# Attention block, 16 images on one core: the next x is loaded and measured one stage earlier

## The chip, the cores and the metric

The kernel runs on one core of a Trainium2 chip. The metric is the device time of one execution in microseconds (us). Matrix products run on TensorE (PE in the profile), elementwise work on VectorE (DVE) and ScalarE (ACT). SyncE (SP) issues most of the transfers, ScalarE's own queue (ACTq) issues the load of x.

## What is computed

The input x is 16 images (batches) of 512 channels by 1024 positions, fp32. The reference, cut to what matters:

```python
hn = _group_norm(x, gamma, beta)                      # 32 groups of 16 channels
qkv = jnp.einsum('bchw,oc->bohw', hn, qkv_w) + qkv_b[None, :, None, None]
q, k, v = jnp.split(qkv, 3, axis=1)                   # each (b, n, c) after a transpose, n = 1024
attn = jax.nn.softmax(jnp.einsum('bnc,bmc->bnm', q, k) * scale, axis=-1)
out = jnp.einsum('bnm,bmc->bnc', attn, v)
out = jnp.einsum('bchw,oc->bohw', out, proj_w) + proj_b[None, :, None, None]
return x + out
```

## The kernel before

The weights are folded ahead of the loop: A = Wq^T Wk (held as `ah`, `al`) and B = Wv^T Wp^T (`bh`, `bl`). With the normalised x called X, the scores are X^T A X and the output is the softmax times (X^T B), plus x. Every fp32 operand is split into a high and a low fp16 part, and every product is three matmuls (high by high, high by low, low by high). The products with A and with X are done on 2x2 blocks with seven block products in place of eight, so sums of blocks are formed first: `e_sum` forms E1 to E4 of X in place in `xs`, `t_sum` those of the left operand.

Each engine runs its own list of instructions, written by hand, one list per batch, in `one(...)`; semaphores tie the lists together. PE's list for batch b has four stages, which this text names:

- **score stage** (`s_stage`): 28 block products of 6 matmuls. Four rounds t = 0..3 of five products, then four M1 products, then four M4 products. The last four wait for `c22_done`, which `s_c22` on DVE raises when it has emptied the PSUM bank.
- **value stage** (`u_stage`): 8 tiles of 12 matmuls, X^T B. ACT's `u_high` and DVE's `u_low` empty each tile.
- **left stage** (`t_stage`): 14 block products for the left operand of batch b+1. The first four wait for `u_evac` (that is `u_low`), the other ten begin when `t_sow` on DVE has raised `t_seed`.
- **output stage** (`o_stage`): 8 tiles of 24 matmuls with the transposed probabilities `pt`. DVE's `weigh` empties them, SP stores them.

Between them the vector engines do, for batch b, the softmax: `row_max` (DVE, 8 tiles of 1024), `row_bias`, `exps` (ACT), `inverse` (DVE), `p_high` (ACT, the fp16 high part into `pq[i % 2]`), `p_low` (DVE, the low part), and then SP's `turn`, a DMA transpose of `pq` into `pt`. There are two `pq` buffers, so `p_high(b, i)` waits until the transpose of tile i-2 has landed. For batch b+1 they do: the load of x into the one buffer `xs` (`load_x`), its statistics (`stats`, `norm_a`, `norm_b`, `norm_c`, with two tiny matmuls `group_means` and `group_vars` on PE), `x_norm`, `x_high` (ACT), `x_low`, `key_bias`, `e_sum`, `e_low` (DVE), `e_high` (ACT), and later `t_q3`, `t_f`, `t_base`, `t_high` (ACT), `t_sow`, `t_low`, `t_sum` (DVE). `xs` holds in turn x, its block sums and the left operand in fp32, so it is free for the next load only when the seventh `t_low` is done (`tl_done`). The order of each list sets everything; there is no planner. In the score stage of before ACT issues the load and DVE measures x at its start; `x_low` 2 and 3, `key_bias` and `e_sum` come in the value stage. Batches 1 to 14 run in a loop of two batches per turn (`batches`), batches 0 and 15 are written out.

Of the kernel before, what the change touches and what calls it, by code (L numbers as in the profile page):

```python
# [7 lines left out]
def attention_block_kernel(nc, x, gamma, beta, qkv_w, qkv_b, proj_w, proj_b, out):  # L8
# [38 lines left out]
    E_ORDER = (E3, E1, E2, E4)  # L47
# [15 lines left out]
    with ctx:  # L63
# [172 lines left out]
        def _(sp_eng):  # L236
# [30 lines left out]
            def one(b, last):  # L267
# [37 lines left out]
        def _(act):  # L305
# [21 lines left out]
            def e_high(bn, n):  # L327
                e = E_ORDER[n]
                wait(act, e_done, 4, bn, n + 1)
# [110 lines left out]
            for n in range(7):  # L440
                t_high(b0, n)
            act.wait_ge(b_scale, 1)
            av(bh[:, :, :], bt32, ACT.Copy, scale=sc[:, 2:3]).then_inc(bh_done, 1)

            def one(b, last):
                bn = nxt(b)
                more = not last
                if more:
                    load_x(b)
                for t in range(3):  # L450
                    s_copy(b, t)
                    s_p7(b, t)
                    s_c11(b, t)
                    s_v(b, t)
                if more:
                    x_norm(bn, 0)
                    x_high(bn, 0)
                s_copy(b, 3)
                s_p7(b, 3)
                if more:  # L460
                    x_norm(bn, 1)
                s_c11(b, 3)
                if more:
                    x_high(bn, 1)
                s_v(b, 3)
                if more:
                    for c in (2, 3):
                        x_norm(bn, c)
                        x_high(bn, c)
                for t in range(HT):  # L470
                    s_c12(b, t)
                exps(b, 0)
                exps(b, 1)
                u_high(b, 0)
                if more:
                    e_high(bn, 0)
# [4 lines left out]
                if more:  # L481
                    e_high(bn, 1)
                u_high(b, 2)
                p_high(b, 1)
                if more:
                    e_high(bn, 2)
                u_high(b, 3)
                p_high(b, 2)
                if more:
                    e_high(bn, 3)  # L490
                u_high(b, 4)
                p_high(b, 3)
                u_high(b, 5)
                exps(b, 4)
                u_high(b, 6)
                exps(b, 5)
# [4 lines left out]
                exps(b, 6)  # L501
                exps(b, 7)
# [4 lines left out]
                p_high(b, 4)  # L507
# [4 lines left out]
                p_high(b, 5)  # L512
                if more:
# [3 lines left out]
                p_high(b, 6)  # L517
                if more:
# [3 lines left out]
                p_high(b, 7)  # L522
# [11 lines left out]
        def _(dve):  # L534
# [80 lines left out]
            def key_bias(bn):  # L615
                for c in range(CT):
                    wait(dve, xn_done, CT, bn, c + 1)
                    if c == 0:
                        ins = v.tensor_scalar(gacc[:, :], xs[:, 0, :], gw[:, 0:1], None, ALU.mult)
                    else:  # L620
                        wait(dve, gp_step, CT, bn, c)
                        ins = v.scalar_tensor_tensor(out=gacc[:, :], in0=xs[:, c, :], scalar=gw[:, c:c + 1],  # L622
                                                     in1=gacc[:, :], op0=ALU.mult, op1=ALU.add)
                    ins.then_inc(gp_step, 1)
# [194 lines left out]
            key_bias(b0)  # L819
# [23 lines left out]
            def one(b, last):  # L843
                bn = nxt(b)
                more = not last
                if more:
                    for i in range(2 * CT):
                        stats(bn, i)
                    wait_apart(dve, stats_seen, stat_step, STATS, bn, 1)
                    norm_a(bn)  # L850
                s_c21(b, 0)
                if more:
                    norm_b(bn)
                    norm_c(bn)
                s_c21(b, 1)
                s_c21(b, 2)
                if more:
                    x_low(bn, 0)
                s_c21(b, 3)
                if more:  # L860
                    x_low(bn, 1)
                s_c22(b, 0)
                row_max(b, 0)
                s_c22(b, 1)
                row_max(b, 1)
                s_c22(b, 2)
                row_max(b, 2)
                s_c22(b, 3)
                row_max(b, 3)
                row_bias(b, 0)  # L870
                if more:
                    x_low(bn, 2)
                    x_low(bn, 3)
                    key_bias(bn)
                    e_sum(bn, 0)
                for i in range(HT, MT):
                    row_max(b, i)
                row_bias(b, 1)
                if more:
                    e_sum(bn, 1)  # L880
                    e_sum(bn, 2)
                    e_sum(bn, 3)
                inverse(b, 0)
                if more:
                    e_low(bn, 0)
# [3 lines left out]
                if more:  # L889
                    e_low(bn, 1)  # L890
                u_low(b, 1)
                p_low(b, 1)
                if more:
                    e_low(bn, 2)
                u_low(b, 2)
                p_low(b, 2)
                if more:
                    e_low(bn, 3)
                u_low(b, 3)
                u_low(b, 4)  # L900
                p_low(b, 3)
                u_low(b, 5)
                u_low(b, 6)
                inverse(b, 2)
# [4 lines left out]
                inverse(b, 3)  # L909
                p_low(b, 4)  # L910
                p_low(b, 5)
                if more:
                    t_low(bn, 0)
                p_low(b, 6)
                if more:
                    t_low(bn, 1)
                p_low(b, 7)
                if more:
                    t_low(bn, 2)
                    t_low(bn, 3)  # L920
# [13 lines left out]
                for n in range(3, NH * CT):  # L934
                    weigh(b, n)
# [4 lines left out]
        def _(pe):  # L940
# [19 lines left out]
            def s_stage(b, last):  # L960
                bn = nxt(b)
                wait(pe, tl_done, 7, b, 7)
                for t in range(HT):
# [15 lines left out]
                    if t == 1 and not last:  # L979
# [60 lines left out]
            def o_stage(b, last):  # L1040
                bn = nxt(b)
                wait(pe, u_evac, MT, b, MT)
                for n in range(NH * CT):
# [5 lines left out]
                    if n in (1, 2, 3, 4, 6, 7):  # L1049
                        if not last:  # L1050
# [5 lines left out]
                    for mt in range(MT):  # L1056
                        mm(dst, uh[:, mt, w], pt[:, mt, m], start=(mt == 0), stop=False)  # L1057
# [51 lines left out]
            def one(b, last):  # L1109
                s_stage(b, last)  # L1110
                u_stage(b)
                if not last:
                    t_stage(nxt(b))
                o_stage(b, last)
# [24 lines left out]
```

## Time and profile before

| what | before |
|---|---|
| time, median of 3 runs | 2135.56 us (2135.49 to 2140.22) |
| the profiled execution: its own time | 2139.32 us |
| its span, first to last instruction | 2137.6 us |
| PE busy | 1961.7 us, 92% |
| DVE busy | 1348.3 us, 63% |
| ACT busy | 1077.8 us, 50% |
| mean granted clock of PE | 0.974 |

The profiled execution is 3.8 us above the median. A matmul record is longer (0.38 us) than the distance to the next one, since matmuls overlap; the busy share of PE is therefore read together with its waits.

### The profile page before, as it was taken

To read this page: it belongs to the slowest core of one execution; us is meant where nothing else is said; L and a number is where in the kernel's file an instruction comes from. 1 tells how busy PE (TensorE), PEld (TensorE's weight loads), DVE (VectorE), ACT (ScalarE), POOL (GpSimd) and SP (SyncE) were. 2 spreads that over 40 slices of the span, in tenths; PEclk is the share of its full clock that TensorE was granted. 3 is DMA by queue.
4 is the path that set the end of the run, shared out by engine and by line. 5 is a ranking of instruction groups with operands and counts; after the bars stand their busy time and mean duration, and the time that the engine had idled before them with its cause. 6 is when DMAs were issued, how large, how long until landed. Compare 5 with 4: busy or idle time off the path is not lost.

```text
span 2137.6 us, 25233 instructions
## 1 busy us (share of the span) xinstructions
PE 1961.7 (92%) x8810; PEld 874.0 (41%) x8810; DVE 1348.3 (63%) x2178; ACT 1077.8 (50%) x1469; POOL 3.8 (0%) x12
## 2 busy tenths in 40 slices
PE   6488989989898998989989898998989999898998
PEld 3133434434343443434434343443434434343443
DVE  7757485764757557485764757567385764758542
ACT  2447364563626547363563726556263563726443
POOL 0000000000000000000000000000000000000000
PEclk9799999999999999999999999999999999999999
DMA  4014325052341414325052331414325052332314
GB/s 148 0 40 79 118 40 146 13 114 85 65 133 32 111 56 89 109 40 158 1 109 89 72 126 29 119 51 94 105 40 158 9 114 77 70 128 40 94 45 119
DMA packets 316856, 174.42 MB, mean 82 GB/s; under 512 B 273440, under 2 KB 273440, under 8 KB 316704
## 3 DMA queue, kind: packets, MB, share of 16 engines
q1 hardware_dynamic: 306416, 140.54, 27.0%
q10 hardware_dynamic: 10288, 31.99, 4.4%
q8 instruction: 78, 1.28, 0.2%
q14 instruction: 74, 0.61, 0.1%
HBM read 71.84 MB, written 33.55 MB: 49 GB/s over the span
## 4 chain that ended last, share of the span: by engine, by line
PE 62%; DVE 23%; issue 7%; DMA 4%; ACT 3%; DVEq 0%; SPq 0%; ACTq 0%
PE bank L949 10%; PE bank L1057 10%; PE bank L1059 10%; PE bank L1058 10%; PE bank L950 10%; PE bank L951 10%; DVE rm L698 4%; DMA pt<-pq 3%; DVE gacc L622 3%; DVE xl L593 3%; DVE sp L658 2%; DVE pq L722 2%; ACT sp L391 2%; DVE ul L664 1%; DVE el L613 1%
## 5 line engine op out<-in xcount | busy, mean ns | idle before, releaser
L1057 PE MATMUL bank<-pt,uh 128*128 128x512 f16 x1024 | 388.8, 380 | 2.8 <-DMA pt<-pq 2.8
L1058 PE MATMUL bank<-pt,uh 128*128 128x512 f16 x1024 | 388.7, 380 | 0.0
L1059 PE MATMUL bank<-pt,ul 128*128 128x512 f16 x1024 | 388.7, 380 | 0.0
L722 DVE SCALAR_TENSOR_TENSOR pq<-sp,psc,pq 128x1024 f16<-128x1024 f32 x128 | 163.9, 1281 | 154.7 <-ACT pq L399 154.6
L729 DVE SCALAR_TENSOR_TENSOR ob<-bank,cu,ob 128x512 f32<-128x512 f32 x128 | 95.7, 748 | 247.3 <-PE bank L1059 247.3
L399 ACT ACTIVATE pq<-sp,psc 128x1024 f16<-128x1024 f32 x128 | 146.3, 1144 | 131.0 <-DVE psc L717 76.7
L1006 PE MATMUL bank<-bh,xh 128*128 128x512 f16 x512 | 194.2, 379 | 18.3 <-DVE ul L664 18.3
L404 ACT ACTIVATE ob<-ob,obias 128x512 f32<-128x512 f32 x128 | 86.9, 714 | 228.3 <-DMA ob<-in_x 228.3
L949 PE MATMUL bank<-eh,lh 128*128 128x512 f16 x512 | 195.6, 382 | 0.0
L950 PE MATMUL bank<-el,lh 128*128 128x512 f16 x512 | 195.3, 381 | 0.0
L951 PE MATMUL bank<-eh,ll 128*128 128x512 f16 x512 | 195.2, 381 | 0.0
L1007 PE MATMUL bank<-bl,xh 128*128 128x512 f16 x512 | 194.0, 379 | 0.0
L1008 PE MATMUL bank<-bh,xl 128*128 128x512 f16 x512 | 194.0, 379 | 0.0
L949 PE MATMUL bank<-xh,ah 128*128 128x512 f16 x192 | 82.5, 430 | 102.2 <-DVE ul L664 65.7
L949 PE MATMUL bank<-xh,lh 128*128 128x512 f16 x384 | 147.6, 384 | 27.1 <-DVE ll L678 13.3
L338 ACT ACTIVATE bank<-bank 128x512 f32<-128x512 f32 x64 | 37.2, 581 | 258.5 <-PE bank L951 258.5
L678 DVE TENSOR_TENSOR ll<-xs,lh 128x1024 f16<-128x1024 f32 x112 | 133.6, 1219 | 42.9 <-ACT lh L386 42.9
L391 ACT ACTIVATE sp<-sp,eb,esc 128x1024 f32<-128x1024 f32 x128 | 157.3, 1232 | 0.0
L698 DVE TENSOR_REDUCE rm<-sp 128x1 f32<-128x1024 f32 x128 | 151.5, 1215 | 6.6
L1057 PEld LDWEIGHTS bank<-pt,uh 128*128 128x128 f16 x1024 | 100.3, 98 | 124.3 <-issue 4.0
L1059 PEld LDWEIGHTS bank<-pt,ul 128*128 128x128 f16 x1024 | 100.4, 98 | 121.3 <-issue 0.8
L1058 PEld LDWEIGHTS bank<-pt,uh 128*128 128x128 f16 x1024 | 100.4, 98 | 121.1 <-issue 0.7
(150 smaller groups left out, 2977.3 us busy)
## 6 DMA issues: line engine op xcount, KB each, us to landing
ob<-in_x SPq DMA_DIRECT2D x128, 256.0 KB, 3.4
out<-ob SPq DMA_DIRECT2D x128, 256.0 KB, 3.1
xs<-in_x ACTq DMA_DIRECT2D x15, 2048.0 KB, 8.6
sp<-in_L_conv_qkv_w SPq DMA_DIRECT2D x8, 256.0 KB, 7.5
xs<-in_x SPq DMA_DIRECT2D x4, 512.0 KB, 12.1
pt<-pq SPq DMA_TRANSPOSE x128, 4.3
sp<-in_L_conv_proj_w SPq DMA_DIRECT2D x1, 1024.0 KB, 10.9
sp<-in_L_conv_qkv_w SPq DMA_DIRECT2D x1, 1024.0 KB, 14.4
```

Source lines behind the costliest of these rows:

```text
L391: av(sp[:, t, :], sp[:, t, :], ACT.Exp, bias=eb[:, t:t + 1], scale=esc[:, 0:1], accum_out=rsum[:, t:t + 1]).then_inc(exp_done, 1)
L698: v.tensor_reduce(rm[:, t:t + 1], sp[:, t, :], axis=AX.X, op=ALU.max).then_inc(row_step, 1)
L722: v.scalar_tensor_tensor(out=pq[i % 2][:, N:2 * N], in0=sp[:, t, :], scalar=psc[:, t:t + 1], in1=pq[i % 2][:, 0:N], op0=ALU.mult, op1=ALU. ...
L949: mm(dst, wh, rh, start=(first and k == 0), stop=False, skip_group_check=True)
L950: mm(dst, wh, rl, start=False, stop=False, skip_group_check=True)
L951: ins = mm(dst, wl, rh, start=False, stop=(k == 1), skip_group_check=True)
L1006: mm(dst, xh[p][:, k, w], bh[:, k, :], start=(k == 0), stop=False)
L1007: mm(dst, xh[p][:, k, w], bl[:, k, :], start=False, stop=False)
L1008: ins = mm(dst, xl[p][:, k, w], bh[:, k, :], start=False, stop=(k == CT - 1))
L1057: mm(dst, uh[:, mt, w], pt[:, mt, m], start=(mt == 0), stop=False)
L1058: mm(dst, uh[:, mt, w], pt[:, MT + mt, m], start=False, stop=False)
L1059: ins = mm(dst, ul[:, mt, w], pt[:, mt, m], start=False, stop=(mt == MT - 1))
```

## The change

The load of the next x is issued by ACT at the end of the batch before (in the output stage, behind the seventh `t_high`), and DVE measures it there between `weigh` 4 and `weigh` 7. `group_means` moves to the middle of PE's last output tile, `group_vars` behind the first score product. `x_norm` and `x_high` start after the second `s_p7` of the score stage; `key_bias`, `x_low` and `e_sum` stand between `s_c21` and `s_c22` on DVE. `e_high` and `e_low` take E1 last. `exps` 4 to 7 and `p_high` 4 to 6 move forward among the `u_high`. The loop holds batches 1 to 12 (six turns), and batches 13 to 15 are written out.

```diff
-    E_ORDER = (E3, E1, E2, E4)
+    E_SUMS, E_ORDER = (E3, E1, E2, E4), (E3, E2, E4, E1)
...
         def batches(eng, one):
-            one((None, 0), False)
-            with eng.Fori(1, NB - 2, 2) as r:
-                one((r, 0), False)
-                one((r, 1), False)
-            one((None, NB - 1), True)
+
+            one((None, 0), True, True)
+            with eng.Fori(1, NB - 3, 2) as r:
+                one((r, 0), True, True)
+                one((r, 1), True, True)
+            one((None, NB - 3), True, True)
+            one((None, NB - 2), True, False)
+            one((None, NB - 1), False, False)
...
-            def load_x(b):
-                bn = nxt(b)
-                wait(act, tl_done, 7, b, 7)
-                src = x_d[bn[1]] if b[0] is None else x_d[b[0] + bn[1]]
+            def load_x(bn):
+
+                wait(act, tl_done, 7, bn, 0)
+                src = x_d[bn[1]] if bn[0] is None else x_d[bn[0] + bn[1]]
...
                 if more:
                     for n in range(2, 7):
                         t_high(bn, n)
+                if later:
+                    load_x(nxt(bn))
                 for n in range(CT, NH * CT):
                     res_bias(b, n)
...
-                s_c21(b, 0)
-                if more:
+                if b[0] is None and b[1] == 0:
+                    all_stats(bn)
+                    s_c21(b, 0)
                     norm_b(bn)
                     norm_c(bn)
+                else:
+                    if more:
+                        norm_c(bn)
+                    s_c21(b, 0)
+                if more:
+                    key_bias(bn, 0)
+                    x_low(bn, 0)
                 s_c21(b, 1)
...
-                for n in range(3, NH * CT):
-                    weigh(b, n)
+                weigh(b, 3)
+                weigh(b, 4)
+                if later:
+                    all_stats(nxt(bn))
+                weigh(b, 5)
+                weigh(b, 6)
+                if later:
+                    norm_b(nxt(bn))
+                weigh(b, 7)
...
-                    if t == 1 and not last:
+                    if t == 1 and first:
                         group_means(bn)
+                    if t == 0 and more and not first:
+                        group_vars(bn)
...
                     for mt in range(MT):
+                        if later and (n, mt) == (7, 4):
+                            group_means(nxt(bn))
```

The order that the lists now have is shown at two places. In all of these rows `bank` 0 to 6 are PSUM banks, `xh1`/`xl1` the halves of the next x, `sp` the scores, `rm` the row maxima.

The first place is DVE at the end of the score stage (batch 0's list; the loop's is the same here). Before (L652 is `s_c21`, L593 `x_low`, L658 `s_c22`, L698 `row_max`):

```order
L652 TENSOR_TENSOR sp<-bank2,sp 128x512
L593 TENSOR_TENSOR xl1<-xs,xh1 128x1024
L658 TENSOR_TENSOR sp<-bank3,sp 128x512
L698 TENSOR_REDUCE rm<-sp 128x1
L658 TENSOR_TENSOR sp<-bank4,sp 128x512
L698 TENSOR_REDUCE rm<-sp 128x1
L658 TENSOR_TENSOR sp<-bank5,sp 128x512
L698 TENSOR_REDUCE rm<-sp 128x1
L658 TENSOR_TENSOR sp<-bank6,sp 128x512
```

With the change (L607 is `x_low`, L613 to L621 the four `e_sum`, L665 `s_c21`, L671 `s_c22`, L711 `row_max`):

```order
L607 TENSOR_TENSOR xl1<-xs,xh1 128x1024
L613 TENSOR_TENSOR xs<-xs 128x2x512
L665 TENSOR_TENSOR sp<-bank2,sp 128x512
L617 TENSOR_TENSOR xs<-xs 128x2x512
L671 TENSOR_TENSOR sp<-bank3,sp 128x512
L619 TENSOR_TENSOR xs<-xs 128x2x512
L671 TENSOR_TENSOR sp<-bank4,sp 128x512
L621 TENSOR_TENSOR xs<-xs 128x2x512
L711 TENSOR_REDUCE rm<-sp 128x1
L671 TENSOR_TENSOR sp<-bank5,sp 128x512
L711 TENSOR_REDUCE rm<-sp 128x1
L671 TENSOR_TENSOR sp<-bank6,sp 128x512
```

The four block sums now stand between the copies that empty PE's banks.

The second place is ACT from the value stage into the left stage, from `u_high` 4 on. Before (L358 is `u_high`, L399 `p_high`, L391 `exps`, L364 `t_q3`):

```order
L358 ACTIVATE uh<-bank4 128x512
L399 ACTIVATE pq1<-sp,psc 128x1024
L358 ACTIVATE uh<-bank5 128x512
L391 ACTIVATE sp,rsum<-sp,eb,esc 128x1024
L358 ACTIVATE uh<-bank6 128x512
L391 ACTIVATE sp,rsum<-sp,eb,esc 128x1024
L358 ACTIVATE uh<-bank0 128x512
L364 ACTIVATE tmp<-bank2 128x512
```

With the change (L361 is `u_high`, L402 `p_high`, L394 `exps`, L367 `t_q3`):

```order
L361 ACTIVATE uh<-bank4 128x512
L394 ACTIVATE sp,rsum<-sp,eb,esc 128x1024
L402 ACTIVATE pq1<-sp,psc 128x1024
L361 ACTIVATE uh<-bank5 128x512
L402 ACTIVATE pq0<-sp,psc 128x1024
L361 ACTIVATE uh<-bank6 128x512
L402 ACTIVATE pq1<-sp,psc 128x1024
L361 ACTIVATE uh<-bank0 128x512
L367 ACTIVATE tmp<-bank2 128x512
```

Two more `p_high` (4 and 5) now stand ahead of the last two `u_high`; before they stood behind `t_q3`.

## Rows read from the trace of the kernel before

**Rows 1.** Busy time by window: batch 1's four stages in order, batch 2's left stage

```profile
core 0: us, PE busy (x) PEld busy (x) DVE busy (x) ACT busy (x) POOL busy (x), PEclk, DMA share, GB/s
243.17:279.70 36.53, 36.53 (x173) 16.86 (x172) 21.65 (x48) 19.60 (x27) 0.00 (x0) 1.00 0.12 37
279.70:302.57 22.87, 21.06 (x97) 9.23 (x95) 21.83 (x28) 12.37 (x18) 0.00 (x0) 1.00 0.03 6
302.57:327.64 25.07, 20.27 (x84) 8.32 (x85) 15.31 (x20) 20.69 (x31) 0.00 (x0) 0.93 0.57 107
327.64:369.08 41.44, 41.44 (x193) 18.78 (x192) 23.17 (x38) 13.89 (x18) 0.00 (x0) 1.00 0.55 156
428.14:454.80 26.66, 20.29 (x85) 8.37 (x86) 15.20 (x20) 20.75 (x31) 0.00 (x0) 0.94 0.53 101
```

**Rows 2.** Waits of PE over the whole span: total us, times, longest

```profile
PE bank L949 <- DVE ul L664: 65.7, 45, 2.6
...
PE bank L949 <- DVE bank L673: 31.0, 16, 8.6
...
PE bank L949 <- issue: 12.7, 5, 2.9
```

**Rows 3.** Timeline (start us, us, work, idle before) of PE, batch 1's left stage

```profile
309.43 0.39 PE L949 MATMUL bank<-xh,ah 128*128 128x512 f16 x1 [2.46 <-DVE ul L664]
...
314.68 0.39 PE L949 MATMUL bank<-xh,ah 128*128 128x512 f16 x1 [0.87 <-DVE bank L673]
```

**Rows 4.** Timeline of PE, first score matmul of batches 1, 3 and 15

```profile
243.17 0.38 PE L949 MATMUL bank<-xh,lh 128*128 128x512 f16 x1
...
497.57 0.39 PE L949 MATMUL bank<-xh,lh 128*128 128x512 f16 x1 [1.17 <-DVE ob L729]
...
2031.00 0.38 PE L949 MATMUL bank<-xh,lh 128*128 128x512 f16 x1
```

**Rows 5.** DMA issues of the page: count, KB each, us from issue to landing

```profile
xs<-in_x ACTq DMA_DIRECT2D x15, 2048.0 KB, 8.6
```

**Rows 6.** Timeline of DVE, batch 1's value stage

```profile
282.75 4.07 DVE L622 SCALAR_TENSOR_TENSOR gacc<-xs,gw,gacc 128x1024 f32<-128x1024 f32 x3
...
288.43 4.59 DVE L698 TENSOR_REDUCE rm<-sp 128x1 f32<-128x1024 f32 x4
...
298.64 0.68 DVE L664 SCALAR_TENSOR_TENSOR ul<-bank,uh 128x512 f16<-128x512 f32 x1
...
299.50 1.28 DVE L722 SCALAR_TENSOR_TENSOR pq<-sp,psc,pq 128x1024 f16<-128x1024 f32 x1
```

**Rows 7.** Groups of the page, costliest first: busy us, mean ns of one | idle before

```profile
L399 ACT ACTIVATE pq<-sp,psc 128x1024 f16<-128x1024 f32 x128 | 146.3, 1144 | 131.0 <-DVE psc L717 76.7
...
L678 DVE TENSOR_TENSOR ll<-xs,lh 128x1024 f16<-128x1024 f32 x112 | 133.6, 1219 | 42.9 <-ACT lh L386 42.9
...
L391 ACT ACTIVATE sp<-sp,eb,esc 128x1024 f32<-128x1024 f32 x128 | 157.3, 1232 | 0.0
```

**Rows 8.** Timeline of ACT, batch 1: a probability copy behind its transpose

```profile
305.17 1.15 ACT L399 ACTIVATE pq<-sp,psc 128x1024 f16<-128x1024 f32 x1 [2.42 <-DMA pt<-pq]
```

**Rows 9.** Timelines of DVE and ACT, last batch: first two low parts, third copy

```profile
2074.98 1.29 DVE L722 SCALAR_TENSOR_TENSOR pq<-sp,psc,pq 128x1024 f16<-128x1024 f32 x1 [1.15 <-ACT pq L399]
...
2076.90 1.28 DVE L722 SCALAR_TENSOR_TENSOR pq<-sp,psc,pq 128x1024 f16<-128x1024 f32 x1
...
2081.48 1.15 ACT L399 ACTIVATE pq<-sp,psc 128x1024 f16<-128x1024 f32 x1 [3.07 <-DMA pt<-pq]
```

**Rows 10.** Timeline of PE, batch 0's score stage after a long wait

```profile
120.53 0.59 PE L1064 MATMUL ps_small<-mv,gmean 128*128 128x4 f32 x2 [5.49 <-DVE mv L555]
...
121.78 0.63 PE L951 MATMUL bank<-eh,ll 128*128 128x512 f16 x1
...
122.21 0.63 PE L949 MATMUL bank<-eh,lh 128*128 128x512 f16 x1
```

**Rows 11.** Timeline of DVE, batch 0: first step of the inverse deviation

```profile
127.69 0.16 DVE L570 TENSOR_SCALAR var<-ps_small 128x4 f32<-128x4 f32 x1 [5.75 <-PE ps_small L1068]
```

More of the change, by code:

```diff
@@ L265, in turn, with one @@
                 sp_eng.dma_start_transpose(pt[:, :, n], pq[i % 2][:, :]).then_inc(pt_in[i % 2], 16)
-            def one(b, last):
+            def one(b, more, later):
                 of = b[1] if b[0] is None else b[0] + b[1]
@@ L441, in _, with one @@
                 t_high(b0, n)
+            load_x(nxt(b0))
             act.wait_ge(b_scale, 1)
             av(bh[:, :, :], bt32, ACT.Copy, scale=sc[:, 2:3]).then_inc(bh_done, 1)
-            def one(b, last):
+            def one(b, more, later):
                 bn = nxt(b)
-                more = not last
-                if more:
[L449 to L454, printed above, removed]
+                s_copy(b, 0)
+                s_p7(b, 0)
+                s_c11(b, 0)
+                s_v(b, 0)
+                s_copy(b, 1)
+                s_p7(b, 1)
                 if more:
                     x_norm(bn, 0)
+                s_c11(b, 1)
+                if more:
                     x_high(bn, 0)
+                s_v(b, 1)
+                if more:
+                    x_norm(bn, 1)
+                s_copy(b, 2)
+                s_p7(b, 2)
+                if more:
+                    x_high(bn, 1)
+                s_c11(b, 2)
+                if more:
+                    x_norm(bn, 2)
+                s_v(b, 2)
+                if more:
+                    x_high(bn, 2)
                 s_copy(b, 3)
@@ L818, in _ @@
             link(v.tensor_scalar(gw[:, :], gw[:, :], sc[:, 1:2], None, ALU.mult))
-            key_bias(b0)
+            for c in range(CT):
+                key_bias(b0, c)
             dve.wait_ge(bt_read, CT)
@@ L871, in one @@
                 if more:
[L872 to L877, printed above, removed]
+                    e_low(bn, 0)
+                    e_low(bn, 1)
+                row_max(b, 4)
+                if more:
+                    e_low(bn, 2)
+                row_max(b, 5)
+                inverse(b, 0)
+                row_max(b, 6)
+                row_max(b, 7)
                 row_bias(b, 1)
                 if more:
[L880 to L885, printed above, removed]
+                    e_low(bn, 3)
                 u_low(b, 0)
@@ L908, in one @@
                     t_sow(bn, 1)
[L909 to L913, printed above, removed]
                 p_low(b, 6)
-                if more:
-                    t_low(bn, 1)
                 p_low(b, 7)
                 if more:
-                    t_low(bn, 2)
-                    t_low(bn, 3)
+                    for n in range(4):
+                        t_low(bn, n)
                     t_sum(bn, 0)
@@ L958, in t_product, with s_stage @@
                 product(bank[bk][:, :], (ah, al, o), slice(j * P, j * P + P), parity(bn), name, first).then_inc(t_full, 1)
-            def s_stage(b, last):
+            def s_stage(b, more):
                 bn = nxt(b)
+                first = b[0] is None and b[1] == 0
                 wait(pe, tl_done, 7, b, 7)
@@ L978, in s_stage @@
                     s_product(b, t, S_B[t], M2, "E2", False)
-                    if t == 1 and not last:
+                    if t == 1 and first:
                         group_vars(bn)
@@ L1038, in t_stage, with o_stage @@
                     t_product(bn, j, T_E[j], W1, "E1", False)
-            def o_stage(b, last):
+            def o_stage(b, more, later):
                 bn = nxt(b)
@@ L1049, in o_stage @@
                     if n in (1, 2, 3, 4, 6, 7):
-                        if not last:
+                        if more:
                             wait(pe, tf_done, 8, bn, {1: 3, 2: 4, 3: 6, 4: 8, 6: 5, 7: 7}[n])
@@ L1107, in _, with one @@
             t_stage(b0)
-            def one(b, last):
-                s_stage(b, last)
+            def one(b, more, later):
+                s_stage(b, more)
                 u_stage(b)
-                if not last:
+                if more:
                     t_stage(nxt(b))
-                o_stage(b, last)
+                o_stage(b, more, later)
             batches(pe, one)
```

116 lines of the change are left out of this document (59 added, 57 removed).

## The prediction

> **What bounds the kernel now.** I read the busy time by window first, then PE's waits, then the timelines around them. A batch has 540 big matmuls; back to back they start 0.216 us apart, so a batch needs 116.6 us of PE, and 116.8 with the tiny group matmuls. The windows show where it takes more. The score stage (168 matmuls, 36.3 us) takes 36.53 and the output stage (192, 41.4 us) takes 41.44: neither has a gap. The value stage (96, 20.7 us) takes 22.87 and the left stage (84, 18.1 us) takes 25.07, or 26.66 in the next batch, with DVE busy for 21.83 of the 22.87 us and the granted clock at 0.93 [rows 1]. So DVE is what the value stage waits for. The list of waits says the same: over the run PE waits 65.7 us for `u_low` and 31.0 us for `t_sow` [rows 2]. In batch 1 these are three short waits, and the ten products that need `t_seed` start at 314.68, which is 71.5 us after that batch's first matmul [rows 3, 4]. From batch 1 to batch 15 there are 14 batches in 1787.8 us, or 127.7 each [rows 4]. That is 10.9 us over the 116.8. Of it 1.4 belong to the returns of the loop: six waits at a batch's start, five of them 12.7 us as "issue", one 1.17 us [rows 2, 4], and reduced clock behind some. That leaves **9.5 us per batch** lost in the value and left stages. Only this can be won or lost.
>
> **What the change moves, on a clock that starts with a batch's first score matmul.**
>
> The load and the statistics first. The load waits for the seventh `t_low`, and DVE's list puts that behind `weigh` 1, about 15 us into the output stage. The x lands 8.6 us later [rows 5], or some 10 beside the other transfers, before `weigh` 4 is done at 26.8 us; eight `stats` and `norm_a` then take 5 us (an estimate: eight passes over 512 columns), and `group_means` wants them at 38.9 us. They are hidden, with some 7 us to spare. `group_vars` costs PE 0.14 us either way. `norm_c` is done at 4.1 us of the score stage, before `x_norm` 0 is reached at 9.9.
>
> **Score stage.** ACT's `x_norm` are paced by `s_p7`; the fourth ends at 24.1. From there DVE has no pause: `key_bias` 3 takes 1.3 (a third of 4.07 [rows 6]), `x_low` 3 waits for `x_high` 3 at 25.5 and ends at 26.8. Then come `e_sum` 0, `s_c21` 3, `e_sum` 1, `s_c22` 0, `e_sum` 2, `s_c22` 1, `e_sum` 3, `row_max` 0, `s_c22` 2. A pass over 1024 columns is 1.22 long and the next one follows after 1.14 (1219 ns for the two-input pass [rows 7], four `row_max` in 4.59 [rows 6]), one over 512 columns takes 0.68 and is followed after 0.6 [rows 6]. So `s_c22` 2 ends at 35.0. PE wants its bank at 33.8: **1.25 us of wait, which before did not exist**. `row_max` 1 and `s_c22` 3 add 1.75, PE has 1.3 of work: 0.45 more. The value stage starts 1.7 us late, at 38.1.
>
> **Value stage.** The two waits in and behind this stage for `u_low` (2.2 us in batch 1: 22.87 less 20.7 [rows 1]) go, since `key_bias` and `e_sum` have left DVE's list. PE ends it at 58.8 and has four left products that need nothing late, to 64.0. Then it needs `t_seed`. DVE ends `row_bias` 0 at 39.7, then four `e_low`, four `row_max`, `row_bias` 1, two `inverse` (0.26 each) and `u_low` 0: 11.4 us, so `p_low` 0 runs 50.5 to 51.8 (1.28 [rows 6]) and `p_low` 1 starts 1.8 later. The transpose behind it is the price that decides. In batch 1 `p_low` 0 ended at 300.78 and `p_high` 2, which waited for its transpose, began at 305.17: 4.4 us, with the two `p_low` 2.9 apart [rows 6, 8]. In the last batch they are 1.9 apart, `p_low` 0 ended at 2076.27 and `p_high` 2 began at 2081.48: **5.2 us** [rows 9]. The change has 1.8, so I take 5.2; 4.4 is the other bound. `p_high` 2 starts at 57.0, `u_high` 4, `exps` 7 (1.23 [rows 7]) and `p_high` 3 (1.14 [rows 7]) end at 60.9, `p_low` 3 ends at 62.2. Its transpose (4.6, between the bounds) lets `p_high` 5 start at 66.8, and **this one now stands ahead of `u_high` 7**. `u_high` 7 ends at 68.5. DVE does `p_low` 5 until 69.2, `u_low` 7, `t_sow` 0: `t_seed` comes at 70.5. Before it came at 71.5. PE waits from 64.0 to 70.6: **6.6 us in one piece** where before it was three.
>
> **Left stage.** The ten products then take 13.0 us, if the clock is full. It won't be. After a wait of 5.49 us in batch 0 the records show matmuls 0.43 us apart (121.78, 122.21) in place of 0.216, the lower level of 1.2 GHz, and twelve matmuls went at it: 2.5 us lost [rows 10]. In the left stages of batches 1 and 2, where no wait for `u_low` is over 2.6 us [rows 2], the clock is at 0.93 and what it costs is between nothing (25.07) and 1.6 us (26.66) [rows 1]. With one long wait per batch I take 2.1, near the 2.5 of the wait that is most like it; the bounds are 0 and 2.5.
>
> The Trainium skill ("TensorE: Matmul & The Clock Gate", section on HAM oscillation) describes a kernel whose data wait comes once per tile and puts every next tile on the low clock, with 1.67 us of reduced clock per tile, which costs 0.83 us. By that figure the left stage would lose 0.8 us, and the sum below would be some 19 us lower. The trace of batch 0 shows more for a wait of this length, and I go by the trace.
>
> **Sum per batch:** 1.7 + 6.6 + 2.1 = 10.4 us lost, against 9.5: +0.9, and 14 times that is +12.6. **Batch 0:** its `x_norm` 0 stands ahead of `s_c11` 1 and needs 13 steps of 0.16 to 0.2 us behind `group_vars`, which came at 127.69 [rows 11]: the third round starts 2.3 us later, even with x loaded 1 us earlier, and with the 1.7 of the score stage against 2.1 won in the value stage it is +2.2. **Last batch:** `exps` 0 no longer waits for the last `s_c12`, -1. **Loop:** one return less, 12.7/5 = 2.5 us and half a clock charge, -3.3. **In all +10.5 us.** The profiled execution's own 2139.3 would be 2149.8; against the median, which is 3.8 lower, **2146**.
>
> The Trainium skill ("Runtime: NRT & Kernel Launch", section on instruction fetch mechanics) says that a taken branch to code outside the prefetched pages stalls until it is fetched. The trace agrees as far as PE's waits at the loop's turn go; by that rule the straight batches 13 to 15 cost nothing, which is how they are counted.
>
> **The rivals.**
>
> *Transposes don't slow each other.* Then 5.2 is 4.4 and 4.6 is 4.4: about 1 us per batch less, 15 times, 2132 to 2133, no change. For it speaks batch 1 [rows 8], against it the last batch [rows 9].
>
> *The clock charge is small.* 0.8, the middle of what the left stages show now, in place of 2.1 is 19 us over 15 batches: 2127, faster. The stage that went through in 25.07 [rows 1] speaks for it, the twelve slow matmuls against it [rows 10].
>
> *The change does what it is for.* DVE is out of the value stage's way early enough that `p_high` never waits, or `s_c22` isn't late: without the score wait alone 15 x 1.7 = 25 us, 2121; with no wait at all some 1995. Against it: two buffers and 4.4 us per transpose [rows 8] leave no way to reach `p_high` 5 before 64.
>
> *One more hand-over is late.* DVE has no pause from 24 to 54 us, so each us lost there (a late `x_high`, a slower `key_bias`) is 15 us: 2161. The point from which it decides is `p_low` 0 later than 51.
>
> *The output stage does not hide x.* The load shares the queues' engines, busy for 0.55 of that stage already [rows 1], with stores and residual loads. It would have to land some 8 us late to hold `group_means`; then each us is 15. I give it little.
>
> **Chances.** Forecast (a few us around 2146) 0.45; transposes free 0.14; clock small 0.12; score wait absent 0.08; no waits at all 0.05; later still 0.13; x late 0.03. A measurement of this kernel tells 0.3% (6.4 us) from nothing. Faster: 0.24; within: 0.24; slower: 0.52. The range leaves out the case without waits and the far side of the late ones: 2120 to 2166. The forecast alone would be 2138 to 2155.
>
> **What would show it.** PE idle in the score stage ahead of the last two M4 products, 1.3 and 0.5 us, put down to `s_c22`. No wait of PE for `u_low`. One wait of about 6.6 us ahead of the fifth left product, put down to `t_sow`. ACT's `p_high` waiting for the transposes, over 60 us in all more than now. A clock of 0.5 for some us behind each of these. Five returns of the loop. If `t_seed` comes before 66 us or the score stage has no gap, the forecast is wrong on the fast side; if the wait for `t_sow` is over 8 us, on the slow side.

## The result and the profile after

| what | before | after |
|---|---|---|
| time, median | 2137.89 us (6 runs, 2132.12 to 2143.41) | 2127.83 us (6 runs, 2123.0 to 2129.16) |
| ratio to before, 95% interval | | 0.9948 [0.9927, 0.9969] |
| span of the profiled execution | 2137.6 us | 2127.4 us |
| mean granted clock of PE | 0.974 | 0.963 |

The changed kernel is 0.5% faster. The forecast was slower, 2146, with a chance of 0.24 for faster. The time lies in the range, and the sign is wrong.

PE's waits over the whole span, in the changed kernel (total us, times, longest):

```profile
PE bank L977 <- DVE bank L686: 94.1, 16, 8.9
PE bank L977 <- DVE sp L671: 19.4, 30, 1.0
...
PE bank L1090 <- DVE ul L677: 5.2, 1, 5.2
...
PE bank L977 <- ACT sp L349: 3.1, 1, 3.1
...
PE bank L977 <- issue: 1.3, 5, 0.3
```

Against [rows 2] the many short waits for `u_low` have gone, the wait for `t_sow` (L686) has grown from 31.0 to 94.1 us, and a new one for `s_c22` (L671) is there, as forecast. What I had not forecast is the last row: the loop's returns, 12.7 us before, are 1.3. A return is the place where PE goes from the end of the loop's list back to its start.

Busy time by window, the changed kernel: batch 2's score, value, left and output stage, then batch 13's left stage:

```profile
core 0: us, PE busy (x) PEld busy (x) DVE busy (x) ACT busy (x) POOL busy (x), PEclk, DMA share, GB/s
372.92:410.96 38.04, 36.75 (x172) 16.50 (x171) 25.34 (x38) 21.93 (x30) 0.00 (x0) 1.00 0.11 35
410.96:431.68 20.72, 20.72 (x98) 9.37 (x97) 17.86 (x29) 16.74 (x25) 0.00 (x0) 1.00 0.27 51
431.68:457.56 25.88, 20.35 (x86) 8.63 (x85) 12.08 (x15) 16.48 (x23) 0.00 (x0) 0.87 0.65 123
457.56:499.13 41.57, 41.57 (x195) 18.91 (x193) 25.83 (x52) 11.17 (x14) 0.00 (x0) 1.00 0.35 121
...
1820.90:1849.30 28.40, 21.23 (x86) 8.85 (x85) 12.81 (x16) 17.33 (x23) 0.00 (x0) 0.82 0.60 111
```

Beside [rows 1]: the score stage is 1.5 us longer, the value stage has no gap, and the left stage, with one wait in place of three, is about as long as before. The score stage's two waits and the left stage's one, in PE's timeline of batch 2. The bracket counts idle time from the end of the last record, and that record is 0.16 us longer than the distance of two matmuls. Where this text adds up the score and left stages' waits and the returns, it counts them from start to start, less 0.216 us, which is 0.16 us more than the bracket:

```profile
407.92 0.39 PE L977 MATMUL bank<-xh,lh 128*128 128x512 f16 x1 [1.04 <-DVE sp L671]
409.65 0.39 PE L977 MATMUL bank<-xh,lh 128*128 128x512 f16 x1 [0.26 <-DVE sp L671]
...
442.55 0.61 PE L977 MATMUL bank<-xh,ah 128*128 128x512 f16 x1 [5.53 <-DVE bank L686]
442.95 0.63 PE L978 MATMUL bank<-xl,ah 128*128 128x512 f16 x1
```

And what ACT's copies `p_high` wait for in the same batch. They are the rows with `pq`; 429.15 is `p_high` 2, 436.14 is 4, 438.82 is 5:

```profile
429.15 1.15 ACT L402 ACTIVATE pq<-sp,psc 128x1024 f16<-128x1024 f32 x1 [1.99 <-DMA pt<-pq]
...
436.14 1.15 ACT L402 ACTIVATE pq<-sp,psc 128x1024 f16<-128x1024 f32 x1 [2.61 <-DMA pt<-pq]
437.19 0.58 ACT L361 ACTIVATE uh<-bank 128x512 f16<-128x512 f32 x1
438.82 1.15 ACT L402 ACTIVATE pq<-sp,psc 128x1024 f16<-128x1024 f32 x1 [1.05 <-DMA pt<-pq]
439.87 0.58 ACT L361 ACTIVATE uh<-bank 128x512 f16<-128x512 f32 x1
```

`u_high` 7 (439.87) stands behind a copy that waits for a transpose; DVE's `t_sow` 0 follows it at 441.80 and PE goes on at 442.55.

I summed the stages of batches 1 to 14 from the first matmul of each (before to after, us): score 516.4 to 532.6, value 317.9 to 290.1, left 358.6 to 364.1, output 580.2 to 582.0, gaps at the loop's returns 14.8 (six) to 2.2 (five). That is -17.0. Batch 0 became 3.5 longer and the last one 3.3, which gives the 10.2 of the spans. Of the score stage's sum before, 4.9 us are reduced clock (0.96) behind three of the returns: 38.02, 38.23 and 38.23 us in place of 36.53. They went with the returns. So the returns gave 12.7 (14.82 - 2.16) + 4.9 = 17.6 us. **All stages together, without them, moved by +0.6 us over 14 batches.**

### The profile page after: what moved, and what is told of

The parts are those of the page before. It is cut to its first block, busy times and chain, and to the rows that moved or that the text cites. A ratio compares the mean times of both kernels' runs of the same rounds, so it can differ in the third digit from the quotient of the medians.

```text
span 2127.4 us, 24911 instructions
## 1 busy us (share of the span) xinstructions
PE 1959.6 (92%) x8810; PEld 877.6 (41%) x8810; DVE 1336.8 (63%) x2178; ACT 1074.1 (50%) x1469; POOL 3.7 (0%) x12
## 3 DMA queue, kind: packets, MB, share of 16 engines
q8 instruction: 76, 1.25, 0.3%
## 4 chain that ended last, share of the span: by engine, by line
PE 61%; DVE 18%; issue 9%; DMA 7%; ACT 5%; DVEq 0%; ACTq 0%; POOL 0%; SPq 0%; POOLq 0%
PE bank L1090 10%; PE bank L1091 10%; PE bank L1092 10%; PE bank L977 10%; PE bank L978 9%; PE bank L979 9%; DMA pt<-pq 7%; DVE rm L711 4%; DVE el L627 3%; DVE pq L735 2%; ACT pq L402 2%; DVE xl L607 1%; DVE sp L671 1%; DVE xs L619 1%; DVE xs L617 1%
## 5 line engine op out<-in xcount | busy, mean ns | idle before, releaser
L402 ACT ACTIVATE pq<-sp,psc 128x1024 f16<-128x1024 f32 x128 | 146.3, 1143 | 122.1 <-DMA pt<-pq 121.3
L394 ACT ACTIVATE sp<-sp,eb,esc 128x1024 f32<-128x1024 f32 x128 | 157.7, 1233 | 44.3 <-DVE eb L722 44.3
L977 PE MATMUL bank<-xh,ah 128*128 128x512 f16 x192 | 81.5, 425 | 99.5 <-DVE bank L686 94.1
L711 DVE TENSOR_REDUCE rm<-sp 128x1 f32<-128x1024 f32 x128 | 152.2, 1210 | 0.0
L979 PE MATMUL bank<-xh,ll 128*128 128x512 f16 x384 | 146.8, 382 | 0.0
## 6 DMA issues: line engine op xcount, KB each, us to landing
sp<-in_L_conv_proj_w SPq DMA_DIRECT2D x1, 1024.0 KB, 10.2
```

Of the source, the lines that this page charges most:

```text
L402: av(pq[i % 2][:, 0:N], sp[:, t, :], ACT.Copy, scale=psc[:, t:t + 1]).then_inc(ph_done, 1)
L711: v.tensor_reduce(rm[:, t:t + 1], sp[:, t, :], axis=AX.X, op=ALU.max).then_inc(row_step, 1)
L977: mm(dst, wh, rh, start=(first and k == 0), stop=False, skip_group_check=True)
L979: ins = mm(dst, wl, rh, start=False, stop=(k == 1), skip_group_check=True)
```

## The experiments

"Changed kernel" is the one just shown. Two questions came out of the result: why all returns of the loop became short, and whether the ledger of the batch was right.

**1. A second late load.** The changed kernel, with one more load of 2 MB of x at each batch's end (into `sp`, which is free then; the data isn't used). ACT also waits for its landing ahead of the next batch's `s_p7`.

```diff
                 for n in range(CT, NH * CT):
                     res_bias(b, n)
+                if more:
+                    wait(act, pl_done, MT, b, MT)
...
+                    act.dma_start(sp[:, 0:CT, :], src).then_inc(spare_in, 16)
```

> The changed kernel with one transfer more: 9 to 10 us before each batch's end ACT also loads 2 MB of x into the score buffer, which nobody reads, so the queues are busy where the old load was. Theory A (at the loop's turn PE waits for its instructions, whose fetch stands behind the 2 MB load): the five returns go from some 0.4 us back to 1.3 to 3 us each, the fetch of the loop's first page begins when the load ends, and the time rises by 10 to 18 us. Theory B (the returns are shorter for another reason, such as where the page borders fall or the statistics that left the batch's start): returns stay at 0.4 us and the time within 3 us of the changed kernel.

Measured 2136.53 us, ratio 1.0008 [0.9996, 1.002]: the whole gain is gone. The span is 11.0 us longer than the changed kernel's, the median 8.7: theory A had 10 to 18, theory B at most 3. The returns last 1.75, 2.39, 1.70, 2.42 and 1.79 us, against 0.36 to 0.48 in the changed kernel, and behind two of them the score stage takes 39.72 in place of 38.04 at reduced clock (0.96). In the other looped batches it stays at 38.04, so ACT's wait costs PE nothing. Windows around one return of each kernel: before, changed, and this one. The second window of each ends behind the return:

```profile
1258.00:1263.30 5.30, 5.30 (x27) 2.35 (x24) 0.75 (x1) 0.00 (x0) 0.00 (x0) 1.00 1.00 383
1263.30:1266.50 3.20, 0.37 (x2) 0.00 (x0) 0.75 (x1) 0.00 (x0) 0.00 (x0) 0.94 0.30 112
```

```profile
1249.00:1254.90 5.90, 5.90 (x30) 2.85 (x29) 1.07 (x3) 0.00 (x0) 0.00 (x0) 1.00 0.26 94
1254.90:1257.90 3.00, 2.68 (x14) 1.03 (x12) 1.08 (x3) 0.00 (x0) 0.00 (x0) 1.00 0.00 0
```

```profile
1257.50:1263.00 5.50, 5.50 (x28) 2.66 (x27) 1.40 (x5) 0.00 (x0) 0.00 (x0) 1.00 1.02 412
1263.00:1266.00 3.00, 0.74 (x5) 0.17 (x3) 0.75 (x1) 0.00 (x0) 0.00 (x0) 1.00 0.30 111
```

The DMA share ahead of the return is 1.00, 0.26 and 1.02. In the trace's packets (queue 8, which the page lists as "instruction", 16384 bytes each) the fetch that belongs to the return starts 2.2 to 2.5 us ahead of the batch's end in the changed kernel. Before, it starts between 1.5 ahead and 0.5 behind; here 0.9 to 0.2 ahead: in both while or just after the load of x drains. At every return of the three kernels the first matmul follows the landing of this fetch by 1.6 to 1.9 us.

The profile puts three returns of experiment 1 and one of before (the 1.17 us in [rows 4]) down to DVE's `weigh`. That can't be the cause: between the two batches of one turn PE starts the next score stage without a gap, and before the same `weigh` has begun (372.92 and 373.12 in the changed kernel).

DVE has a return of its own, and that one did not become short. These are its waits at the returns before and in the changed kernel:

```profile
DVE st L549 <- issue: 13.6, 6, 2.3
```

```profile
DVE var L584 <- issue: 11.8, 5, 2.5
```

**2 and 3. Before, with the loop of batches 1 to 12; and that with x loaded behind the seventh `t_high`.** Nothing else of the change is in them.

```diff
-            with eng.Fori(1, NB - 2, 2) as r:
+            with eng.Fori(1, NB - 3, 2) as r:
...
+            one((None, NB - 3), False)
+            one((None, NB - 2), False)
```

```diff
                     for n in range(2, 7):
                         t_high(bn, n)
+                    if not (b[0] is None and b[1] == NB - 2):
+                        load_x(nxt(bn))
```

> The kernel before, with only the loop cut to batches 1 to 12 and 13 to 15 written out. Both theories: one return less of six, so 2 to 5 us less than before; the returns that stay cost 1.3 to 3 us each by theory A. If page borders decide (theory B) they may change with this cut: then they can be short here too, and some 15 us come off.

> The kernel before with that loop, and x loaded in the output stage behind the seventh t_high; the statistics stay where they were. Theory A: the returns fall to about 0.4 us and the low clock behind them goes, some 12 to 17 us less than before. Theory B: as the kernel with the short loop alone. In both the waits of the value and left stages stay at 9.5 us per batch.

Measured 2135.5 us, 0.9994 [0.9978, 1.001], and 2128.68 us, 0.9971 [0.9952, 0.9991]. The shorter loop alone gives nothing that can be told: its five returns still last 1.35 to 2.73 us, 10.3 in all. With the early load they last 0.13 to 0.36, 1.0 in all. The step between the two was 7 us by the medians and 9.6 by the spans. Against before, experiment 3 is 6 us faster, less than the 12 to 17 expected. A new wait took some back: behind each return PE waits for DVE's measurement of x, which stands at the head of DVE's list behind DVE's own return (2.5 us at most, 11.7 in all). The score stages there are 0.65 to 1.10 us longer, 4.5 in all (the first row is that of experiment 2, the second of experiment 3):

```profile
PE ps_small L1066 <- DVE mv L557: 5.5, 1, 5.5
```

```profile
PE ps_small L1066 <- DVE mv L557: 8.3, 6, 5.1
```

So the load's place makes PE's returns short. In the changed kernel, whose statistics moved with the load, this wait is not there in the looped batches.

**4. `p_high` 4 and 5 behind `t_q3`.** In the changed kernel the two copies, and `p_low` 4 and 5 with them, go back behind the left stage's first evacuations, where they stood before. `p_high` 6 and 7 behind them move back by one place each.

```diff
                 u_high(b, 5)
-                p_high(b, 4)
                 u_high(b, 6)
-                p_high(b, 5)
                 u_high(b, 7)
                 if more:
                     t_q3(bn, 0)
                     t_q3(bn, 1)
+                p_high(b, 4)
```

> The changed kernel with p_high and p_low of tiles 4 and 5 behind t_q3 and t_sow. If the hand-over of pq through the transposes is what holds t_seed (my ledger), t_sow 0 comes by 63.5 us of the batch, PE's wait of 5.7 us in front of the fifth left product goes with its 2 us of low clock, and the last batch's 5.4 us too: 7.5 us times 15, some 110 us less, about 2015 us. Rival: DVE's serial work from x_low to u_low holds it, and the wait stays above 4 us: at most 20 us less.

Measured 2006.59 us, 0.9397 [0.9381, 0.9413]. The left stage of batch 2:

```profile
416.83:434.96 18.13, 18.13 (x86) 8.18 (x85) 9.23 (x13) 12.58 (x19) 0.00 (x0) 1.00 0.66 125
```

No wait, full clock, 18.13 us, which is what 84 matmuls need. It is so in all looped batches; batch 13 takes 19.74. Moving the copies was worth some 120 us (121 by the medians, 119.7 by the spans), more than the 110 expected, and the rival's 20 fell. The left stages of batches 1 to 14 gave 108.5 of it.

**5 to 8. Who sets `t_seed`?** Four variants of the changed kernel: `s_c22` 2 and 3 ahead of the fourth `e_sum`, whose edit is shown (5); only `p_high` 5 behind (6); `s_c22` first and `p_high` 4, 5 behind (7); that with `p_high` 3 behind as well (8).

```diff
                 s_c22(b, 1)
+                s_c22(b, 2)
+                s_c22(b, 3)
                 if more:
                     e_sum(bn, 3)
                 row_max(b, 0)
-                s_c22(b, 2)
                 row_max(b, 1)
-                s_c22(b, 3)
```

> The changed kernel with s_c22 2 and 3 taken ahead of the fourth e_sum and row_max 0, so that the score stage's wait of 1.20 + 0.42 us should go. Theory A (the wall is t_seed: DVE's list has no pause from 24 us of the batch to p_low 0, its work stays the same, so p_low 0, the transposes and t_seed stay where they are on the batch's clock): the score stage takes 36.4, the value stage starts 1.6 us earlier, and PE waits 1.6 us longer for t_sow, 7.3 in place of 5.7. The time stays at 2128 (2124 to 2133). Rival B (the score wait is worth what it lasts, as my forecast's rival priced it): 15 x 1.6 = 25 us less, 2104.

> The changed kernel with only p_high 5 and p_low 5 moved behind t_q3 and t_sow; p_high 4 stays ahead of u_high 6. Theory A (p_high 5's place ahead of u_high 7 is the price in my ledger): without it u_high 6 and 7 follow p_high 4 at 437.2 in batch 2 of the changed kernel's trace, DVE's t_sow 0 comes 2.1 us earlier, PE waits 3.6 in place of 5.7; with the low clock behind the wait as long as now that is 14 x 2.1 = 29 us less, about 2099; with it gone 2071. Rival B (both p_highs are equal, since t_sow follows the sum of the waits): half of the 121 us that moving both was worth, 2067. Rival C (p_high 4 alone keeps t_seed where it is): 2128.

> The kernel with p_high 4 and 5 behind t_sow and s_c22 2 and 3 ahead of the fourth e_sum and row_max 0. Theory A: in the run with p_high moved alone t_sow 0 ends at 421.91 of batch 2 and PE takes the fifth left product at 421.99, so there is no slack. The score stage gives 1.6 us and the left stage takes 1.6 back, waiting for t_sow 0 behind p_low 3: 2006 (2002 to 2010). Rival B (t_sow had slack): 2006.6 - 25 = 1982.

> The kernel before in this list with p_high 3 and p_low 3 behind t_q3 and t_sow as well. Theory A: t_sow 0 then ends 2 us earlier (about 419.9 on the clock on which PE wants it at 420.3), so neither the score wait nor the wait for t_sow is left, 15 x 1.6 = 25 us less than with the p_highs moved alone: 1982 (1978 to 1988). Rival B (u_high 5 to 7 still wait behind p_high 2 and exps 7, and t_q3 is late): some 1 us of wait per batch stays, 1997. Rival C (the transposes of tiles 3 to 7 come too late for the output stage or hold ACT's t_high): over 2007.

| | median us | ratio, 95% interval | score stage | wait for `t_sow` |
|---|---|---|---|---|
| 5 | 2127.86 | 0.9959 [0.9948, 0.9971] | 36.40 | 7.3 |
| 6 | 2091.69 | 0.9798 [0.9779, 0.9817] | 38.04 | 3.5 to 4.2 |
| 7 | 2010.81 | 0.9414 [0.9398, 0.943] | 36.40 | 1.6 |
| 8 | 1998.97 | 0.9357 [0.9338, 0.9376] | 36.40 | none; 0.5 later on |

In 5 the score stage's 1.6 us of wait went and the wait for `t_sow` grew by the same 1.6:

```profile
369.87:406.27 36.40, 36.40 (x171) 16.68 (x170) 23.68 (x36) 21.78 (x30) 0.00 (x0) 1.00 0.12 36
...
439.52 0.61 PE L977 MATMUL bank<-xh,ah 128*128 128x512 f16 x1 [7.19 <-DVE bank L686]
```

The same in 7, where `t_sow` 0 had no slack left: `[1.46 <-DVE bank L687]` stands in its timeline at 421.41 where experiment 4 has nothing. Theory A had 5 right (2128) and 7 within 5 us: 2006 forecast, 0.8 above its range. The rival (each wait is worth what it lasts) fell by over 20 us in both. In 6 theory A's 2099 was 7 too high. Of the 37.8 us by which its span is shorter than that of the changed kernel, batch 0 gave 6.4, the last batch 3.1 and batch 13 4.4, which I had not counted; the others gave 1.8 on average, near the 2.1 expected. In 8 neither the score stage's wait nor the one for `t_sow` is left in the looped batches, but it came out 17 above theory A's 1982 and beside rival B's 1997. Rival B's wait is there at half its size: 0.5 us per batch, late in the left stage, for ACT's `t_base`. The rest is not rival B: the last batch took 108.8 us up to its last matmul in place of 103.5, and the returns are 0.2 to 1.8. The DMA share in the 3 us ahead of the five returns is 0.37, 0.25, 0.17, 0.28 and 0.26, for returns of 1.83, 0.37, 0.23, 1.27 and 1.23 us; ahead of the changed kernel's first it is 0.09. Stores are under way there, four of them issued from 6 us before, but they stand ahead of the return of 0.37 as well, so that they are the cause is not shown.

**9. No loop.** The changed kernel with all batches written out. It asks why `p_high` 2 came 5.2 us behind `p_low` 0 in one batch and 4.6 in the others.

```diff
-            with eng.Fori(1, NB - 3, 2) as r:
-                one((r, 0), True, True)
-                one((r, 1), True, True)
-            one((None, NB - 3), True, True)
+            for i in range(NB - 2):
+                one((None, i), True, True)
```

> The changed kernel with all 16 batches written out, no loop. What is asked: why p_high 2 follows p_low 0 after 5.2 us in one batch of every trace so far and after 4.6 in all others. In all traces the long one is the first batch behind the loop (batch 15 of before, batch 13 of the others), and a fetch on the second instruction queue starts 4.0 us behind p_low 0 in it. Theory A (it belongs to leaving the loop): without a loop no batch has it, the left stage is 25.8 in all, and the five returns of 0.4 us go too: 2.6 + 2.0 us less, 2123. Rival B (it belongs to code that runs for the first time): every batch has 5.2 and a left stage of 28.4, 12 x 2.6 = 31 us more, 2157. Rival C (it falls where a fetch happens to fall between the first two transposes): some batches have it, those with such a fetch, and none of the others. On the loop returns: no gap of PE between batches.

Measured 2124.36 us, 0.9937 [0.992, 0.9954]; theory A had 2123, and rival B fell: the distance is 4.61 to 4.78 us in all batches, and the left stages of batches 1 to 14 take 25.65 to 26.50. By this distance A and C are both still possible, since no fetch fell ahead of `p_high` 2 here. What tells them apart is batch 0, ahead of any loop, in experiments 5, 7, 8 and 10: there the distance is 6.3 to 6.5. So I counted all 192 batches of the twelve kernels by the instruction packets (queues 8 and 14 of the page) that start from 1 us behind `p_low` 0 until 0.3 us before `p_high` 2:

| second `p_low` behind the first | packet in between | batches | `p_high` 2 behind the end of `p_low` 0, us |
|---|---|---|---|
| 2.7 to 2.9 us | none | 52 | 4.38 to 4.68 |
| 2.9 us | queue 14, 8192 bytes | 2 | 4.45, 4.46 |
| 1.8 or 1.9 us | none | 125 | 4.58 to 4.80 |
| 1.8 or 1.9 us | queue 14, 8192 bytes | 5 | 5.19 to 5.23 |
| 1.8 us | queue 8, 16384 bytes | 4 | 6.30 to 6.48 |
| 1.8 us | both | 4 | 6.30 to 6.66 |

With the two `p_low` close together, the batches with and without such a packet don't overlap, which speaks for rival C: two close transposes become long where an instruction fetch falls among them. All these packets start 4.0 to 4.64 us behind `p_low` 0; one that started at 0.14 (experiment 9, batch 8) changed nothing. On queue 14 it was the first batch behind the loop in every kernel that has one, which is why it looked as if it belonged to the loop.

The transposes' own packets (queue 1, 256 bytes each) show it directly. In batch 12 of experiment 5, without a fetch, 1252 of them start between 4.5 and 6.0 us behind `p_low` 0. In batch 0, with a fetch from 4.04 to 5.20, there are 79. Experiment 9 has the same without a loop: in batch 4 a fetch starts at 4.91 us, too late for the first transpose, and the second lands at 7.93. In batch 11 a fetch starts at 6.54, and it lands at 8.55. In the other twelve of batches 1 to 14 it lands at 6.81 to 6.90. So theory A's cause fell too, and it is rival C. The changed kernel's batch 13, DVE's `p_low` 0 and 1 and ACT's `p_high` 2:

```profile
1812.61 1.28 DVE L735 SCALAR_TENSOR_TENSOR pq<-sp,psc,pq 128x1024 f16<-128x1024 f32 x1
...
1814.41 1.27 DVE L735 SCALAR_TENSOR_TENSOR pq<-sp,psc,pq 128x1024 f16<-128x1024 f32 x1
...
1819.12 1.15 ACT L402 ACTIVATE pq<-sp,psc 128x1024 f16<-128x1024 f32 x1 [2.60 <-DMA pt<-pq]
```

Experiment 2 shows the same from the other side. The last batch of before, from which I had read the 5.2 [rows 9], was the first behind its loop. In experiment 2 it is the third, with the same distance of 1.9 between the `p_low`, no packet in between, and `p_high` 2 starts 4.65 us behind `p_low` 0:

```profile
2074.12 1.28 DVE L724 SCALAR_TENSOR_TENSOR pq<-sp,psc,pq 128x1024 f16<-128x1024 f32 x1 [1.15 <-ACT pq L401]
...
2076.03 1.28 DVE L724 SCALAR_TENSOR_TENSOR pq<-sp,psc,pq 128x1024 f16<-128x1024 f32 x1
...
2080.05 1.15 ACT L401 ACTIVATE pq<-sp,psc 128x1024 f16<-128x1024 f32 x1 [2.50 <-DMA pt<-pq]
```

**10. The last batch put right.** Experiment 8, but `p_high` 3 and `p_low` 3 stay ahead of `u_high` 5 in the batch that has no left stage.

```diff
                 exps(b, 7)
+                if not more:
+                    p_high(b, 3)
                 u_high(b, 5)
```

> The kernel with s_c22 2, 3 first and p_high 3, 4, 5 behind t_q3 and t_sow, but in the last batch, which has no left stage, p_high 3 and p_low 3 stay ahead of u_high 5 to 7. Theory A (the last batch of the run with p_high 3 moved everywhere took 108.8 us in place of 103.5 or 102.3, since its output stage needs the transpose of tile 3 and nothing lies between): the last batch is back at 102.3 to 103.5, 5.3 to 6.5 us less, 1993 (1990 to 1996). Rival B (the last batch's loss is from the tiles 4 to 7 coming later): no change, 1999.

Measured 1991.48 us, 0.9322 [0.9304, 0.9339]. The last batch is at 103.4 us up to its last matmul, and theory A (1993) held. This is the fastest version, 6.8% under before. Its batch 6 takes 117.3 us without the return behind it, of which 116.8 are matmuls.

## Why the prediction was wrong

| term of the sum, us | forecast | measured |
|---|---|---|
| stages of batches 1 to 14, without the returns | +12.6 | +0.6 |
| batch 0 | +2.2 | +3.5 |
| last batch | -1 | +3.3 |
| returns of the loop | -3.3 | -17.6 |
| in all | +10.5 | -10.2 |

Two terms are off by more than 10 us, and each of them alone turns the sign: the returns (14.3 too little gain) and the stages (12.0 too much loss). That the time lies in the range all the same is due to the range's width.

**The first step that failed is the loop's term.** "One return less, 12.7/5 = 2.5 us and half a clock charge, -3.3" took the price of a return as fixed and counted returns. It measured -17.6. Experiments 1 and 3 show that the price for PE depends on what the queues carry when PE comes to the loop's end: 1.3 to 3.0 us with the 2 MB of x just landing, 0.1 to 0.6 without. The change moved that load to end 16 us before. The trace of before had it: `xs<-in_x` of 8.6 us [rows 5] issued at the head of ACT's own next list. I never set its time beside the returns. I asked of the load only whether it hides x, not what else it had been holding up. This term alone turns +10.5 into -3.8.

The Trainium skill ("Runtime: NRT & Kernel Launch", section on instruction fetch mechanics) says that a taken branch to a page outside the window waits for its fetch. The traces agree: at every return a fetch of 16384 bytes lands ahead of the first matmul, and even the shortest, 0.13 us in experiment 3, is a gap.

**The second is the transposes' price, a mis-sized term.** I took 5.2 us, measured 4.6. It is most of what made the stages' term +12.6 in place of +0.6. That the two `p_low` stand 1.8 apart costs 0.2 (4.4 to 4.6), not 0.8. The batch behind the 5.2 differs in a second thing, the fetch, and I put all of it down to the first. I had that row as a rival's counter-evidence as well, so one row carried both.

**The left stage.** Forecast 6.6 us of wait, measured 5.7; `p_high` 2 starts at 56.2 of the batch where forecast 57.0, `p_high` 5 at 65.9 for 66.8: of the 0.9, the first transpose gave 0.6 and `p_low` 0 0.2. Over 14 batches the 0.9 is about the stages' error of 12.0. The clock behind it cost 25.83 - 18.13 - 5.70 = 2.0 us, forecast 2.1. The Trainium skill's 0.83 us per wait ("TensorE: Matmul & The Clock Gate", section on HAM oscillation) would have been too low by more than half; the twelve slow matmuls of batch 0 [rows 10] told more of it.

**The score stage** was forecast at 1.25 and 0.45 us, measured 1.20 and 0.42. The value stage's waits went, the x load did not hold PE, and `p_low` 0 ends 51.6 us into batch 2, forecast 51.8.

**Batch 0** was forecast +2.2 and came +3.5: PE also waits 3.1 us for ACT's `s_copy`, behind `x_norm`. Part of the 3.5 belongs to this one execution. DVE waited 3.8 us for its x, and the score stage took 53.0 us; in experiments 1, 6 and 9, where batch 0's lists are the same up to there, DVE waited 2.5 to 2.6 us and the stage took 50.4 to 50.6. **The last batch** was forecast -1 and came +3.3: I looked only at `exps` 0. The output stage there follows the value stage directly and wants `u_low` 7, which stands behind `p_high` 4 and 5: PE waits 5.2 us for it, where before it waited 2.8 us for a transpose. The same fault that I had found for the left stage I did not look for here.

**The rivals.** "The clock charge is small" gave 2127, the time that was measured, by luck: the charge is 2.0, not 0.8. "Transposes don't slow each other" (2132, chance 0.14) was nearly right about the transposes, 4.6 against its 4.4. "The change does what it is for" named the right obstacle, the two `pq` buffers, and I held it for a wall. It is one for `p_high` 4 and 5, and nothing that PE waits for there needs them. Experiment 4 takes them out of the way and comes to 2007, experiment 10 to 1991; the rival had priced "no wait at all" at 1995, where its own terms (2146 less 15 x 10.4) give 1990. The claim "only this can be won or lost", the 9.5 us per batch, was wrong in one direction, since the returns lay outside of it.

## What to carry to other kernels

A cost that the profile calls "issue" at a loop's return is no constant: set the transfers' times beside it before you count it, look at each engine's own return, and keep large loads clear of the turn. Ahead of a price read from one batch, ask what else sets that batch apart, the first one behind a loop above all. When a moved instruction waits for a transfer, look at what stands behind it in each kind of batch (looped, first, last): here two copies in front of `u_high` 6 and 7 hid a gain of 6%, and taking away the score stage's wait only made the one behind them longer.

## What the runs showed of the hardware

- PE's return of the loop: 0.13 to 0.6 us where the DMA queues were quiet ahead of it (DMA share 0.09 in the 3 us before the changed kernel's first), 1.3 to 3.0 us where a 2 MB load (DMA share 1.0) was ending. In experiments 8 and 10, with stores under way, it was 0.2 to 1.8 us. DVE's return took 2.2 to 2.5 us before, in the changed kernel and in experiment 3, wherever the load stood.
- Reduced clock behind a long wait is not set by the wait's length alone. Behind 5.7 us it cost 1.8 to 2.1 in the changed kernel's batches 1 to 12, behind 7.3 us 1.8 to 2.4 in those of experiment 5, but 2.9 behind the 7.3 of the changed kernel's batch 13 and 1.3 behind the 7.1 of experiment 9's batch 11. Behind waits of 3.5 to 4.2 us it was between 0 and 2.9, mostly 1.6 and 2.9 in turn. Behind 1.6 us it was nothing (19.75 - 18.13 - 1.62), with full clock in all twelve looped batches of experiment 7.
- A DMA transpose of 512 KB within SBUF lets its buffer be written again 4.4 us behind the last write when the next one follows after 2.9 us, and 4.6 when it follows within 1.8 us. An instruction fetch among the two makes that 5.2 (8192 bytes) or 6.3 and more (16384 bytes); where the transposes were 2.9 apart it cost the first of them nothing. Behind the start of a fetch of 16384 bytes the transposes' packets nearly stopped: 79 in 1.5 us in place of 1252. No experiment placed a fetch on purpose.
- Fetches and data hinder each other both ways: the load delays the fetch at the loop's return, and the fetch delays the transposes.
